# Local attention: one more empty turn between projections and transposes where two streams take turns

## Chip, cores, metric

The kernel runs on one core of a Trainium2 chip. The core's engines have instruction queues of their own and meet at semaphores: TensorE (PE in the profile; its weight loads are PEld), VectorE (DVE), ScalarE (ACT), GpSimd (POOL) and SyncE (SP), which here only issues transfers. The metric is the device time of one execution in microseconds.

## What is computed

A chain of four blocks of attention and feed-forward work over 16 batches of 256 tokens with 256 features, in single precision. The change touches one of its six stages, a two-layer transformer with windowed local attention (8 heads of 64, windows of 128 keys), run on every batch. One layer, shortened:

```
def _layer(x, wqkv, qs, ksc, wo, lg, lb, w1, b1, w2, b2):
    h = shift_token(x)                       # half of the features moved one token on
    q, k, v = split(h @ wqkv, 3)             # 512 each, to 8 heads of 64
    q = l2norm(q) * qs ; k = l2norm(k) * ksc
    q, k = rotary_xpos(q, k)
    o = local_attention(q, k, v)             # softmax over the own and the preceding window
    x = x + o @ wo
    h = layernorm(shift_token(x), lg, lb)
    a, g = split(h @ w1 + b1, 2)             # 682 each
    return x + (a * gelu(g)) @ w2 + b2
```

## The kernel before

The stage is `local` (L2135). Two streams, made by `stream(x)` (L2155), work on two batches at a time: stream 1, called L here (it leads), and stream 0, called F (it follows). Each has four of the eight PSUM banks and its own buffers. A round (`rounds`, eight of them) takes one batch of each stream through both layers, called a and b. A batch is two blocks of 128 tokens, j = 0 and 1.

Nothing schedules: every engine has a generator for each half of a layer, `pe_head`/`pe_tail`, `act_head`/`act_tail` and so on, and `by_turns` (L240) advances the two streams' generators alternately, F first. What stands between two `yield`s is a turn, and the order in which turns are emitted is the order of each engine's queue. The two streams of an engine share that queue, so an instruction that waits holds up the other stream's instructions behind it. An empty turn (a `yield` with nothing ahead of it) emits nothing; it moves the rest of its stream by one turn against the other stream.

`both` (L2567) pairs them: F does head a, tail a, head b, tail b, and L does tail a, head b, tail b and then the head a of the next round; its first head a is run alone before the rounds (`first`, called the opening head here). A head has 13 turns and a tail 7. So F's turns 1 to 7 of a head stand beside L's tail, its turns 8 to 13 beside L's turns 1 to 6 of the next head, and F's tail beside L's turns 7 to 13.

On TensorE a head is: transposes of the normalised input h (L2212); the projections to q, k and v for j = 0 and then 1 (L2220, six products each); an empty turn; transposes of the rotated queries and keys for j = 0 and 1 (L2231), which wait for VectorE's scaling (L2474); scores for j = 0 (L2242) and j = 1 (L2249, the second half in a turn of its own, which waits for VectorE's masking with maximum, L2493); transposes of the probabilities (L2265), which wait for ScalarE's exponentials (L2377); the output products (L2276 for j = 0, L2287 for j = 1), which wait for ScalarE's copies of these transposes (L2385); transposes of the output (L2295), which wait for VectorE's normalising (L2507). A tail is: output projection (L2305), token shift (L2314, L2316), transposes (L2323), three turns with two chunks each of the gated feed-forward (L2332), and its second product (L2343).

ScalarE copies PSUM to SBUF (hT L2354 and L2355, q and k L2360, v L2362, transposed q and k L2372), squares (L2365), does the exponentials and the gelu (L2408). VectorE sums the squares (L2458, then L2461), does the cosine half of the rotation (L2463), adds the sine half and scales (L2470, L2474); in the tail it multiplies the gate (L2542) and adds the residual (L2547 and what follows it). GpSimd raises the sums to the power -1/2 (L2423) and does the sine half (L2429, four products).

Of the kernel before, what the change touches and what calls it, by code (L numbers as in the profile page):

```python
# [131 lines left out]
def program(nc, a, out, nb, stages, ctx):  # L132
# [55 lines left out]
    def bank(b, n=512, parts=P):  # L188
        return psum[0:parts, b, 0:n]
# [1945 lines left out]
    def local(s):  # L2135
# [19 lines left out]
        def stream(x):  # L2155
# [36 lines left out]
            def free(eng, k, i, use):  # L2192

                eng.wait_ge(b[k].free, b[k].n(s, i, use))

            def ready(eng, k, i, use):

                eng.wait_ge(b[k].ready, b[k].n(s, i, use) + 1)

            def taken(eng, k, i, use):  # L2200

                eng.wait_ge(b[k].free, b[k].n(s, i, use) + 1)

            def pe_head(pe, i, l):
# [10 lines left out]
                for j in range(NT):  # L2216
# [5 lines left out]
                        ins.then_inc(b[c].ready, 1)  # L2222
                    yield
                yield
                for j in range(NT):
                    pe.wait_ge(scaled_l.ready, scaled_l.n(s, i, f"{j}{L}") + 1)
                    for c, n in ((2, "tq"), (3, "tk")):
                        free(pe, c, i, f"{n}{j}{L}")
                        src = turned[j][:, c - 2].rearrange("p h d -> p (h d)")
                        for m in range(NI):  # L2230
                            ins = pe.transpose(psum[:, c0 + c, m * P:(m + 1) * P], src[:, m * P:(m + 1) * P], ident)  # L2231
                        ins.then_inc(b[c].ready, 1)
                    yield
# [115 lines left out]
            def act_head(act, i, l):  # L2349
# [7 lines left out]
                for j in range(NT):  # L2357
# [8 lines left out]
                                   ACT.Square).then_inc(sq_l.ready, 1)  # L2366
                    yield
                yield
                for j in range(NT):
                    for c, n, dst in ((2, "tq", qT), (3, "tk", kT)):  # L2370
                        ready(act, c, i, f"{n}{j}{L}")
                        act.activation(dst[:, :, j * P:(j + 1) * P], bank(c0 + c).rearrange("p (a b) -> p a b", a=NI), ACT.Copy).then_inc(b[c].free, 1)  # L2372
                    yield
# [40 lines left out]
            def pool_head(pool, i, l):  # L2414
                L = l
                if l == "a":
                    f.ln_power(pool, s, i)
                yield
                yield
                yield  # L2420
                for j in range(NT):
                    pool.wait_ge(ssq_l.ready, ssq_l.n(s, i, f"{j}{L}") + 1)
                    pool.tensor_tensor(rn[:, j, :], ssq[:, j, :], minus_half[:, 0:2 * WH], ALU.pow).then_inc(rn_l.ready, 1)  # L2423

                    for c in range(2):
                        taken(pool, c, i, f"{'qk'[c]}{j}{L}")
                        n = "qk"[c]
                        for a_, b_ in ((slice(0, HALF), slice(HALF, WD)), (slice(HALF, WD), slice(0, HALF))):
                            ins = pool.tensor_tensor(other[j][:, c, :, a_], qk[j][:, c, :, b_],  # L2429
                                                     sin["ab".index(l)][n][:, j, a_].unsqueeze(1).broadcast_to([P, WH, HALF]), ALU.mult)  # L2430
                    ins.then_inc(other_l.ready, 1)
                    yield
                for _ in range(8):
                    yield

            def pool_tail(pool, i, l):
# [8 lines left out]
            def dve_head(dve, i, l):  # L2445
# [9 lines left out]
                def turn(j):  # L2455

                    dve.wait_ge(sq_l.ready, sq_l.n(s, i, f"{j}{L}") + 1)
                    dve.tensor_reduce(ssq[:, j, :], other[j].rearrange("p a b c -> p (a b) c"), AXIS_X, ALU.add).then_inc(dve_steps, step.one())  # L2458
                    dve.wait_ge(dve_steps, step.done)

                    dve.tensor_scalar(ssq[:, j, :], ssq[:, j, :], 1e-24, None, ALU.max).then_inc(ssq_l.ready, 1)  # L2461
                    for c, n in enumerate("qk"):
                        dve.tensor_tensor(turned[j][:, c], qk[j][:, c],  # L2463
                                          cos["ab".index(l)][n][:, j].unsqueeze(1).broadcast_to([P, WH, WD]), ALU.mult).then_inc(dve_steps, step.one())

                def scale(j):
                    dve.wait_ge(other_l.ready, other_l.n(s, i, f"{j}{L}") + 1)
                    dve.wait_ge(dve_steps, step.done)
                    flat = turned[j].rearrange("p a b c -> p (a b c)")
                    dve.tensor_tensor(flat, flat, other[j].rearrange("p a b c -> p (a b c)"), ALU.add).then_inc(rot_l.ready, 1)  # L2470
                    dve.wait_ge(rot_l.ready, rot_l.n(s, i, f"{j}{L}") + 1)
                    dve.wait_ge(rn_l.ready, rn_l.n(s, i, f"{j}{L}") + 1)
                    t16 = turned[j].rearrange("p a b c -> p (a b) c")
                    dve.tensor_tensor(t16, t16, rn[:, j, :].unsqueeze(2).broadcast_to([P, 2 * WH, WD]), ALU.mult).then_inc(scaled_l.ready, 1)  # L2474

                turn(0)
                yield
                turn(1)
                scale(0)
                yield  # L2480
                scale(1)
# [300 lines left out]
```

## Time and profile before

| | us |
|---|---|
| median of 3 runs (lowest to highest) | 6089.03 (6077.76 to 6096.35) |
| profiled execution, its own time | 6072.0 |
| its span, first to last instruction | 6070.1 |
| local attention, 1776 to 3836 us of the span | 2060 |
| one round in it (129.16 + 123.42) | 252.58 |
| TensorE busy in the span | 4893.0 |

A row of the timeline has the start in microseconds from the span's beginning, the time from the first start to the last end of the merged instructions, the engine, the line, the operation, output and input with their shapes, the count, and in brackets the idle time ahead of it with the engine and line that ended it.
### The profile page before, as it was taken

To read this page: it belongs to the slowest core of one execution; us is meant where nothing else is said; L and a number is where in the kernel's file an instruction comes from. 1 tells how busy PE (TensorE), PEld (TensorE's weight loads), DVE (VectorE), ACT (ScalarE), POOL (GpSimd) and SP (SyncE) were. 2 spreads that over 40 slices of the span, in tenths; PEclk is the share of its full clock that TensorE was granted. 3 is DMA by queue.
4 is the path that set the end of the run, shared out by engine and by line. 5 is a ranking of instruction groups with operands and counts; after the bars stand their busy time and mean duration, and the time that the engine had idled before them with its cause. 6 is when DMAs were issued, how large, how long until landed. Compare 5 with 4: busy or idle time off the path is not lost.

```text
span 6070.1 us, 67493 instructions
## 1 busy us (share of the span) xinstructions
PE 4893.0 (81%) x22786; PEld 3768.0 (62%) x22786; DVE 2514.5 (41%) x5876; ACT 2077.1 (34%) x4170; POOL 1019.2 (17%) x854
## 2 busy tenths in 40 slices
PE   6877778777678888888888888788777788869997
PEld 4656656566556666666666666567655577757665
DVE  3565565655433433434344343344433233342113
ACT  3444344443334444434444343222222233312221
POOL 1222121211111212112121121000000001013004
PEclk7888888888778889898898988777778878869999
DMA  2000000000100000000000000100000100111113
GB/s 89 1 1 1 1 1 1 1 1 0 65 4 1 1 1 1 1 1 1 1 1 1 1 1 1 52 2 2 1 0 0 44 3 2 64 40 63 46 46 101
DMA packets 73691, 97.53 MB, mean 16 GB/s; under 512 B 7900, under 2 KB 62192, under 8 KB 73328
## 3 DMA queue, kind: packets, MB, share of 16 engines
q1 hardware_dynamic: 63504, 74.08, 3.7%
q0 software_dynamic: 6144, 16.79, 0.9%
q10 hardware_dynamic: 3808, 3.67, 0.2%
q8 instruction: 130, 2.13, 0.1%
q14 instruction: 105, 0.86, 0.0%
HBM read 63.31 MB, written 31.20 MB: 16 GB/s over the span
## 4 chain that ended last, share of the span: by engine, by line
issue 49%; PE 31%; POOL 9%; DVE 8%; ACT 2%; DMA 0%; POOLq 0%; SPq 0%; ACTq 0%; DVEq 0%; another core or an unknown queue 0%
PE psum L481 4%; PE psum L1484 4%; POOL arena L2014 3%; PE psum L461 3%; POOL arena L2429 3%; PE psum L472 3%; PE psum L2332 2%; PE psum L1499 2%; PE psum L499 1%; DVE small L673 1%; PE psum L1456 1%; DVE arena L676 1%; PE psum L2343 1%; POOL arena L1625 1%; PE psum L445 1%
## 5 line engine op out<-in xcount | busy, mean ns | idle before, releaser
L472 PE MATMUL psum<-consts,arena 128*77 128x128 f32 x1536 | 299.3, 361 | 381.0 <-ACT arena L593 272.7
L472 PEld LDWEIGHTS psum<-consts,arena 128*77 128x77 f32 x1536 | 242.7, 200 | 422.9 <-ACT arena L593 296.9
L2220 PE MATMUL psum<-arena,hT 128*128 128x512 f32 x768 | 375.6, 643 | 63.2 <-ACT hT L2355 63.2
L2332 PE MATMUL psum<-arena 128*128 128x256 f32 (+1 forms) x1536 | 402.0, 421 | 29.8 <-ACT arena L2399 29.8
L481 PEld LDWEIGHTS psum<-arena 77*128 77x128 f32 x3072 | 381.9, 203 | 16.9 <-issue 10.5
L370 POOL TENSOR_TENSOR rstd<-variance,minus_half 128x2 f32<-128x2 f32 x128 | 91.0, 711 | 1773.9 <-DVE variance L356 1773.9
L2332 PEld LDWEIGHTS psum<-arena 128*128 128x128 f32 (+1 forms) x1536 | 300.5, 202 | 125.0 <-issue 60.2
L481 PE MATMUL psum<-arena 77*128 77x17 f32 x3072 | 372.9, 269 | 2.3 <-ACT arena L593 2.3
L2014 POOL TENSOR_TENSOR arena<-arena 128x1024 f32<-128x1024 f32 x128 | 245.2, 1935 | 404.6 <-ACT arena L1950 329.8
L2423 POOL TENSOR_TENSOR small<-small,minus_half 128x16 f32<-128x16 f32 x64 | 209.6, 3274 | 608.7 <-DVE small L2461 608.7
L585 ACT ACTIVATE arena<-arena 128x1232 f32<-128x1232 f32 x96 | 118.1, 1230 | 564.6 <-DVE arena L676 564.6
L2377 ACT ACTIVATE arena<-arena,small 128x256 f32<-128x256 f32 (+1 forms) x512 | 225.1, 442 | 235.8 <-DVE small L2499 235.8
L2220 PEld LDWEIGHTS psum<-arena,hT 128*128 128x128 f32 x768 | 155.6, 210 | 241.8 <-issue 237.0
L593 ACT ACTIVATE arena<-psum 77x512 f32<-77x512 f32 x384 | 216.3, 588 | 247.7 <-PE psum L472 247.4
L461 PE MATMUL psum<-arena 128*128 128x308 f32 x768 | 271.4, 506 | 23.5 <-DVE arena L676 17.5
L613 POOL TENSOR_TENSOR arena<-arena,consts 128x616 f32<-128x616 f32 x96 | 129.1, 1366 | 877.6 <-ACT arena L556 558.2
L1484 PE MATMUL psum<-arena 128*128 x568 | 267.0, 593 | 0.0
L1861 PE MATMUL psum<-hT,arena 128*128 128x256 f32 x1024 | 241.2, 391 | 0.9 <-DVE arena L2031 0.9
L461 PEld LDWEIGHTS psum<-arena 128*128 128x128 f32 x768 | 169.2, 230 | 88.7 <-issue 35.0
L1861 PEld LDWEIGHTS psum<-hT,arena 128*128 128x128 f32 x1024 | 201.2, 200 | 29.6 <-DVE arena L2031 1.3
L2542 DVE SCALAR_TENSOR_TENSOR arena<-psum,cols,arena 128x256 f32<-128x256 f32 x192 | 88.7, 480 | 305.5 <-ACT arena L2408 160.5
L2507 DVE TENSOR_TENSOR arena<-psum,small 128x512 f32<-128x512 f32 x64 | 44.3, 692 | 407.9 <-PE psum L2276 236.5
(287 smaller groups left out, 9870.9 us busy)
## 6 DMA issues: line engine op xcount, KB each, us to landing
arena<-L_sorted SPq DMA_DIRECT2D x71, 128.0 KB, 2.1
L_sorted_out<-arena SPq DMA_DIRECT2D x71, 128.0 KB, 1.7
L_sorted<-arena SPq DMA_DIRECT2D x8, 1024.0 KB, 11.3
arena<-in_ctx SPq DMA_DIRECT2D x64, 77.0 KB
arena<-in_L3f_g SPq DMA_DIRECT2D x9, 512.0 KB, 8.7
arena<-in_L3f_u SPq DMA_DIRECT2D x9, 512.0 KB, 8.9
arena<-in_L3f_d SPq DMA_DIRECT2D x9, 512.0 KB, 9.5
out<-X SPq DMA_DIRECT2D x16, 256.0 KB, 2.5
```

Source lines behind the costliest of these rows:

```text
L461: ins = pe.matmul(psum[:, c0 + g, 0:GRP * S2], QT[:, k, j * P:(j + 1) * P], Kd[:, g * GRP:(g + 1) * GRP, :].rearrange("p h k -> p (h k)"), ...
L472: ins = pe.transpose(psum[0:S2, c0 + g % 2, q * P:(q + 1) * P], Pj[j][:, g * GRP + q, :], ident)
L481: ins = pe.matmul(psum[:, c0 + 2, hh * (HD + 1):(hh + 1) * (HD + 1)], PT[:, hh, :], V[:, hh, :], start=True, stop=True)
L593: act.activation(PT[:, g * GRP:(g + 1) * GRP, :].rearrange("p a b -> p (a b)"), bank(c0 + g % 2, parts=S2), ACT.Copy).then_inc(b.free, 1)
L1484: ins = pe.matmul(bank(b), slotsT[t % 2][:, k, :], arena[:, bass.ds(at + (q * KD + k) * FF3, FF3)], start=k == 0, stop=k == KD - 1)
L1861: ins = pe.matmul(psum[:, b, q * TOK:(q + 1) * TOK], wt[n][:, k, m * P:(m + 1) * P], hT[:, k, :], start=k == 0, stop=k == KD - 1)
L2014: pool.tensor_tensor(S[hh], x, y, ALU.add).then_inc(S_l.ready, 1)
L2220: ins = pe.matmul(bank(c0 + c), hT[:, k, j * P:(j + 1) * P], wt["wqkv"][:, k, c * INNER:(c + 1) * INNER], start=k == 0, stop=k == KD - 1)
L2332: ins = pe.matmul(psum[0:M, c0 + c, 0:TOK], wt["w1"][:, k, at + m * P:at + m * P + M], hsT[:, k, :], start=k == 0, stop=k == KD - 1)
L2377: ins = act.activation(Pj[j][:, hh, :], Pj[j][:, hh, :], ACT.Exp, scale=QK_SCALE, bias=nmax[:, j, hh:hh + 1], accum_out=den[:, j, hh:hh + 1])
L2423: pool.tensor_tensor(rn[:, j, :], ssq[:, j, :], minus_half[:, 0:2 * WH], ALU.pow).then_inc(rn_l.ready, 1)
L2429: ins = pool.tensor_tensor(other[j][:, c, :, a_], qk[j][:, c, :, b_], sin["ab".index(l)][n][:, j, a_].unsqueeze(1).broadcast_to([P, WH, HA ...
```

## The change

All four generators of a head get one empty turn more: TensorE and ScalarE two empty turns between the projections and the transposes of queries and keys instead of one, GpSimd nine at the end instead of eight. On VectorE the turn is put between `turn(1)` (sum of squares and cosine half for j = 1) and `scale(0)` (sine half and scaling for j = 0). A head then has 14 turns: F's turns 8 to 14 stand beside L's turns 1 to 7, and F's tail beside L's turns 8 to 14.

```
@@ pe_head
                         ins.then_inc(b[c].ready, 1)
                     yield
                 yield
+                yield
                 for j in range(NT):
                     pe.wait_ge(scaled_l.ready, scaled_l.n(s, i, f"{j}{L}") + 1)
@@ act_head
                                    ACT.Square).then_inc(sq_l.ready, 1)
                     yield
                 yield
+                yield
                 for j in range(NT):
                     for c, n, dst in ((2, "tq", qT), (3, "tk", kT)):
@@ pool_head
-                for _ in range(8):
+                for _ in range(9):
                     yield
@@ dve_head
                 turn(0)
                 yield
                 turn(1)
+                yield
                 scale(0)
                 yield
                 scale(1)
```

Line numbers of the changed kernel are one higher on TensorE behind L2224, two higher on ScalarE and GpSimd, and two or three higher on VectorE.

TensorE's queue, from L's gating chunks 2 to 5 to F's scores for j = 0. Before:

```order
L2332 MATMUL psum<-arena 128x256 x2
...
L2231 MATMUL psum<-consts,arena 128x128 x8
...
L2332 MATMUL psum<-arena 128x256 x2
...
L2332 MATMUL psum<-arena 42x256 x2
...
L2231 MATMUL psum<-consts,arena 128x128 x4
...
L2343 MATMUL psum<-arena 128x256 x12
...
L2242 MATMUL psum<-arena 128x128 x8
```

After:

```order
L2333 MATMUL psum<-arena 42x256 x2
...
L2232 MATMUL psum<-consts,arena 128x128 x8
...
L2344 MATMUL psum<-arena 128x256 x12
...
L2232 MATMUL psum<-consts,arena 128x128 x4
...
L2243 MATMUL psum<-arena 128x128 x8
```

F's transposes for j = 0 (L2231, L2232 after) now stand behind L's last gating chunk (the rows with 42) instead of ahead of the last two, and those for j = 1 behind L's second feed-forward product (L2344) instead of ahead of it; F's scores follow them directly.

TensorE's queue, from F's scores for j = 1 to F's second output product (L2287, L2288 after), with L's transposes of h (L2212) and L's projections (L2220) in between. Before:

```order
L2249 MATMUL psum<-arena 128x256 x4
...
L2212 MATMUL psum<-consts,h1 128x128 x4
...
L2265 MATMUL psum<-consts,arena 128x128 x4
...
L2220 MATMUL psum<-arena,hT1 128x512 x6
...
L2276 MATMUL psum<-arena 128x64 x8
...
L2265 MATMUL psum<-consts,arena 128x128 x12
...
L2220 MATMUL psum<-arena,hT1 128x512 x4
...
L2287 MATMUL psum<-arena 128x64 x16
```

After:

```order
L2212 MATMUL psum<-consts,h1 128x128 x4
...
L2250 MATMUL psum<-arena 128x256 x4
...
L2220 MATMUL psum<-arena,hT1 128x512 x6
...
L2266 MATMUL psum<-consts,arena 128x128 x4
...
L2220 MATMUL psum<-arena,hT1 128x512 x2
...
L2277 MATMUL psum<-arena 128x64 x8
...
L2266 MATMUL psum<-consts,arena 128x128 x12
...
L2288 MATMUL psum<-arena 128x64 x16
```

L's transposes of h now come ahead of the last four of F's scores, L's first projection ahead of F's first probability transposes, and L's second projection ahead of F's first output product instead of between the probability transposes for j = 1 and the second output product.

VectorE's queue, from F's first output normalising (L2507, L2510 after) to L's scaling. Before:

```order
L2507 TENSOR_TENSOR arena<-psum,small 128x512
...
L2458 TENSOR_REDUCE small<-arena 128x16
L2461 TENSOR_SCALAR small<-small 128x16
L2463 TENSOR_TENSOR arena<-arena 128x512 x2
...
L2507 TENSOR_TENSOR arena<-psum,small 128x512
...
L2458 TENSOR_REDUCE small<-arena 128x16
L2461 TENSOR_SCALAR small<-small 128x16
L2463 TENSOR_TENSOR arena<-arena 128x512 x2
L2470 TENSOR_TENSOR arena<-arena 128x1024
L2474 TENSOR_TENSOR arena<-arena,small 128x1024
```

After:

```order
L2460 TENSOR_REDUCE small<-arena 128x16
L2463 TENSOR_SCALAR small<-small 128x16
L2465 TENSOR_TENSOR arena<-arena 128x512 x2
...
L2510 TENSOR_TENSOR arena<-psum,small 128x512
...
L2460 TENSOR_REDUCE small<-arena 128x16
L2463 TENSOR_SCALAR small<-small 128x16
L2465 TENSOR_TENSOR arena<-arena 128x512 x2
...
L2510 TENSOR_TENSOR arena<-psum,small 128x512
L2472 TENSOR_TENSOR arena<-arena 128x1024
L2476 TENSOR_TENSOR arena<-arena,small 128x1024
```

L's sums and rotations for j = 0 and 1 have each moved ahead of one of F's normalisings, and L's scaling for j = 0 now follows the second normalising directly. In the same way F's first scaling (L2470, L2474) has moved behind VectorE's products for L's gating chunks 2 and 3. On ScalarE the copy of L's hT now stands between F's two sets of exponentials instead of behind both, and L's copies for each projection ahead of F's copies of the probability transposes instead of behind them. GpSimd's queue is the same.

## Rows read from the trace of the kernel before

**Rows 1.** Table by stretch: microseconds, busy PE, PEld, DVE, ACT, POOL, clock, transfers.
```profile
1776.00:3836.00 2060.00, 1734.38 (x8134) 1274.62 (x8134) 815.39 (x2530) 806.09 (x2033) 431.48 (x370) 0.88 0.01 1
2727.64:2856.80 129.16, 107.70 (x509) 78.87 (x507) 53.11 (x165) 50.38 (x127) 27.54 (x24) 0.88 0.00 1
2856.80:2980.22 123.42, 107.30 (x508) 78.95 (x509) 47.80 (x148) 50.50 (x127) 26.14 (x22) 0.90 0.00 1
```

**Rows 2.** TensorE's waits in the stage: for whom, total us, times, longest us.
```profile
PE psum L2231 <- DVE arena L2474: 119.7, 36, 7.7
PE psum L2220 <- ACT hT L2355: 63.2, 16, 5.0
```

**Rows 3.** Timeline of TensorE in the b period.
```profile
2740.42 7.07 PE L2332 MATMUL psum<-arena 128*128 128x256 f32 x32
2749.92 1.09 PE L2231 MATMUL psum<-consts,arena 128*128 128x128 f32 x8 [2.43 <-DVE arena L2474]
2750.85 5.38 PE L2332 MATMUL psum<-arena 128*128 128x256 f32 x16
...
2778.03 7.31 PE L2220 MATMUL psum<-arena,hT 128*128 128x512 f32 x12 [4.95 <-ACT hT L2355]
...
2788.70 5.32 PE L2220 MATMUL psum<-arena,hT 128*128 128x512 f32 x12
...
2803.54 1.97 PE L2231 MATMUL psum<-consts,arena 128*128 128x128 f32 x8 [4.56 <-DVE arena L2474]
...
2810.68 1.04 PE L2231 MATMUL psum<-consts,arena 128*128 128x128 f32 x8
```

**Rows 4.** Timeline of TensorE in the a period: F's scores and L's first projection.
```profile
2893.25 1.27 PE L2242 MATMUL psum<-arena 64*128 64x128 f32 x13
...
2904.78 7.09 PE L2220 MATMUL psum<-arena,hT 128*128 128x512 f32 x12 [3.49 <-ACT hT L2355]
```

**Rows 5.** Timeline of VectorE in the b period.
```profile
2747.31 1.23 DVE L2470 TENSOR_TENSOR arena<-arena 128x1024 f32<-128x1024 f32 x1
...
2749.71 0.87 DVE L2542 SCALAR_TENSOR_TENSOR arena<-psum,cols,arena 128x256 f32<-128x256 f32 x2
...
2763.07 0.69 DVE L2547 TENSOR_TENSOR arena<-psum,arena 128x512 f32<-128x512 f32 x1 [6.23 <-PE psum L2343]
...
2765.25 0.29 DVE L2493 CUSTOM_DVE_ANT_0 arena<-psum,consts 128x128 f32<-128x128 f32 x1
...
2767.31 0.75 DVE L351 BATCH_NORM_STATS2 stats<-X 128x6 f32 x2
...
2770.12 0.42 DVE L2493 CUSTOM_DVE_ANT_0 arena<-psum,consts 128x256 f32<-128x256 f32 x1
...
2798.18 1.21 DVE L2458 TENSOR_REDUCE small<-arena 128x16 f32<-128x1024 f32 x1
...
2800.92 1.23 DVE L2470 TENSOR_TENSOR arena<-arena 128x1024 f32<-128x1024 f32 x1
```

**Rows 6.** Timeline of ScalarE in the b period: exponentials and the copy of hT.
```profile
2767.34 0.40 ACT L2377 ACTIVATE arena<-arena,small 128x128 f32<-128x128 f32 x1 [8.10 <-DVE small L2499]
...
2773.33 0.51 ACT L2377 ACTIVATE arena<-arena,small 128x256 f32<-128x256 f32 x1 [2.81 <-DVE small L2499]
...
2777.28 0.36 ACT L2354 ACTIVATE hT<-psum 128x256 f32<-128x256 f32 x1
```

**Rows 7.** Timeline of TensorE in the opening head, which runs alone.
```profile
1815.33 2.43 PE L2242 MATMUL psum<-arena 64*128 64x128 f32 x13 [0.78 <-ACT arena L2372]
...
1837.35 4.82 PE L2287 MATMUL psum<-arena 128*128 128x64 f32 x32 [0.78 <-ACT arena L2385]
```

**Rows 8.** Table by stretch: opening head's scores, L's projection, L's first transposes.
```profile
1815.00:1825.00 10.00, 9.67 (x40) 7.97 (x40) 5.26 (x41) 3.95 (x20) 0.00 (x0) 0.50 0.00 0
2778.00:2782.00 4.00, 3.96 (x5) 1.84 (x6) 0.00 (x0) 1.02 (x3) 0.00 (x0) 0.51 0.00 0
2804.00:2809.20 5.20, 5.20 (x18) 4.40 (x17) 2.45 (x2) 1.19 (x2) 2.04 (x3) 0.50 0.00 0
```

More of the change, by code:

```diff
@@ L2224, in pe_head @@
                 yield
+                yield
                 for j in range(NT):
@@ L2368, in act_head @@
                 yield
+                yield
                 for j in range(NT):
@@ L2432, in pool_head @@
                     yield
-                for _ in range(8):
+                for _ in range(9):
                     yield
@@ L2478, in dve_head @@
                 turn(1)
+                yield
                 scale(0)
```

## The prediction

> **What bounds the kernel now.** I read first the table of busy times by stretch. The stage that the diff touches, the local attention, is 2060 us of the 6070, and in it TensorE is busy for 1734 us, VectorE, the next, for 815 [rows 1]. In that stage TensorE is idle or slow only where its queue stands at a wait, so the list of its waits is the next view: the longest total is 119.7 us at the transposes of queries and keys (L2231) for VectorE's scaling (L2474), and the second 63.2 us at the projections (L2220) for ScalarE's copy of hT [rows 2]. The timeline then tells where these lie. One round of two batches is two periods: stream F does layer b while stream L ends b and begins the next a (2727.64 to 2856.80 us), then F does layer a while L ends a and begins b (to 2980.22) [rows 1]. I call them the b and the a period; the loop repeats them to within a few tenths of a microsecond, so I cost one of each. The reader is to see in the rows of TensorE four waits in the first 76 us of the b period: 2.43 us before F's first transposes, 4.95 before L's projections, 4.56 before L's first transposes, and between them slow matmuls [rows 3].
>
> **What the change does to the order.** It adds no instruction and no wait; an empty turn costs nothing. All that can count is who stands behind whom in four queues. In the opening head, which one stream runs alone, nothing moves. In the pairing of F's second half with L's head nothing moves either: the extra turn shifts both alike. So only the stretch from L's gating chunks to L's second transposes changes, and I walk through it once.
>
> **F's transposes behind the last gating chunks.** Now TensorE waits 2.43 us at F's first transposes because VectorE has to do F's second rotation and the scaling (two operations of 1.22 us) first, and then runs chunks 4 and 5 in 5.38 us where 32 such matmuls before the wait took 7.07, that is 3.5 for 16 [rows 3]. After, chunks 4 and 5 follow chunks 2 and 3 directly. Their banks come free in time: VectorE multiplies chunks 2 and 3 (0.87 us) ahead of the scaling that began at 2747.31, so at 2748.2, and TensorE writes the first of these banks only after four matmuls (0.9 us from 2747.3) [rows 3, 5]. The scaling ends at about 2747.3 + 0.9 + 2.5 = 2750.7, and TensorE asks for it at 2747.3 + 3.5 = 2750.8: covered, but by 0.1 us only. If that cover fails by some tenths, it costs these tenths. The gain is 2.43 + 1.9 = 4.3 us. What is late next are the scores: nothing stands any more between F's second transposes and them, so they wait for ScalarE's two copies. The opening head has this wait uncovered, at 0.78 us [rows 7]. The scores start 4.3 - 0.8 = 3.5 us earlier, in both periods alike.
>
> **L's projections ahead of F's probabilities.** Before, ScalarE ran F's two sets of exponentials in a row and copied hT only after them, so TensorE stood 4.95 us [rows 3, 6]. After, the copy stands between the two sets. I follow the chain in the b period. L's last product now comes ahead of F's second transposes (0.9 us), so VectorE's epilogue begins at 2763.07 - 4.3 - 0.9 = 2757.9. The epilogue lasts 2.2 us, L's layer norm, which now comes ahead of the first masking, 2.8, and that masking with its maximum 2.1 [rows 5]: 2765.0. The first exponentials take 3.2 us (2767.34 to 2.81 before 2773.33), the hT copies 0.75 [rows 6]: L's first projection starts at 2768.9 instead of 2778.03, 9.1 us earlier. F's last scores and L's transposes of h lie inside that wait and cost nothing. In the a period L's norm is no part of it: the scores start at 2893.25 - 3.5 = 2889.8, the first masking behind their first 1.3 us, and 2.1 + 3.2 + 0.75 later the projection, at 2897.2 instead of 2904.78: 7.5 us earlier [rows 4 to 6]. I let the first projection take what it takes now, 7.3 us, since a wait of 2 us is left ahead of it; at full clock it is 5.3 as in the second one [rows 3].
>
> **What follows, and what it gives back.** F's eight probability transposes now come after the projection; eight take 1.04 us at full clock [rows 3], less the overlap with what follows, 0.9. F's second output product loses the projection that covered ScalarE's four copies; uncovered, that wait was 0.78 us in the opening head [rows 7]. So this product starts 9.1 - 0.9 - 0.8 = 7.4 us earlier in the b period, 7.5 - 1.7 = 5.8 in the a period.
>
> **L's first transposes.** Now VectorE, after F's second normalising, still has L's second reduction and rotation to do before the scaling: 2798.18 to 2800.92, 2.74 us, and all of it lies in TensorE's wait of 4.56 [rows 3, 5]. After, these stand ahead of the normalising, in time in which VectorE is idle. The wait becomes 4.56 - 2.74 = 1.8 us, the start 10.1 and 8.5 us earlier. From these transposes to the second ones it is 7.14 us now, with TensorE at half clock [rows 3, 8]; a shorter wait may give back up to half of that, and I count 0.6. A period gains 10.7 (b) or 9.1 (a).
>
> **The sum.** There are eight a periods; of the eight b periods the last has no next head of L, so that only its first step gains, 3.5. So 8 x 9.1 + 7 x 10.7 + 3.5 = 151 us, against the profiled execution's 6072.0 us: 5921. That execution is 17 us below the median of the runs, 6089.0, so I forecast 6089 - 151 = **5938 us**. (Differences under 0.3%, 18 us, can't be told from none.)
>
> **What the clock could take.** The rows on it: while TensorE had stood for 4.95 us, the projection behind it began at a granted clock of 0.51, the lower level of 1.2 GHz; and in the opening head the stretch from the scores on, which begins with the 0.78 us wait, stayed at 0.50 for ten microseconds although TensorE was busy for 9.67 of them [rows 7, 8]. So it doesn't always rise once matmuls run, and after the change the waits around the scores (0.8, 0.5, 1.2 and 2 us) lie closer together than now. The Trainium skill, "TensorE: Matmul & The Clock Gate", section "A second HAM failure mode: psum-queue depth-cycling", speaks against the change here: it tells of a kernel whose matrix engine paused briefly between groups of matmuls, so that its clock went up and down and throughput was lost at each return. By that rule the second rival holds and the time is its 5989 us; the opening head's row leans that way, while the second projection of now, after shorter gaps, runs at 5.3 us and leans against it.
>
> **Rivals.**
> - *The clock holds everywhere* (no wait over 2 us is left in this stretch): the projection takes 5.3 instead of 7.3, and 0.6 more comes back at L's transposes, 2.6 a period: 5938 - 15 x 2.6 = 5899. Against it: the 2.43 us wait of now is already followed by slow matmuls.
> - *The clock stays low through L's first projection*: 12 matmuls at twice 0.43 us are 10.3 us, 3.0 to 3.4 more than I count: 5938 + 51 = 5989. For it the opening head.
> - *L's transposes wait as long as now*, because VectorE's scaling, which runs while GpSimd multiplies for the second half, slows GpSimd or is itself late: 15 x 2.7 = 41, 5979. Against it: GpSimd's work for the first half then has some 5 us of slack behind F's output products.
> - *Slower*: the place is the whole stretch from F's scores to L's second transposes. At full clock it holds 28.7 us of matmuls, of which I count 2.6 us of loss. Each further microsecond of it at 1.2 GHz costs another, so the 10 us gained are gone once 41 us are needed, at a mean granted clock below 0.70 (the opening head's scores had 0.50). At 0.65 it is 44 us, 3 more than before: 6089 + 15 x 3 = 6134.
> - *It doesn't do what it says*, because the waits moved are re-formed one place on: 6089. The order of instructions speaks against that.
>
> **Chances.** Forecast 0.62, with a range of its own of 5920 to 5960; clock holds 0.12; slow projection 0.13; transposes wait 0.06; slower 0.04; nothing 0.03. The two slow ones of the faster cases reach to 5989, the fast one to 5899: a range of 5899 to 5990 leaves out the last two and the fringe of the others. Faster by over 0.3%: the first four, 0.93; within: 0.03; slower: 0.04.
>
> **What would show it.** In the changed kernel's trace the wait at the transposes for VectorE's scaling should fall from 119.7 to some 40 us (11 of them in the opening head, 1.8 a period), that at the projections from 63.2 to about 30, a new wait of 0.8 for ScalarE's copies should stand ahead of the scores and ahead of the second output product, and a round should last about 233 us instead of 252.6. It would be wrong if the projection behind the hT copy starts less than 6 us earlier, if the new waits exceed 2 us, or if the granted clock between F's scores and L's second transposes is under 0.70.

## The result and the profile after

The changed kernel takes **5949.97 us** (median of 4 runs, 5937.42 to 5953.2) where the kernel before, run beside it, takes 6083.4 (4 runs, 6069.35 to 6096.35): a ratio of 0.9771 (95% interval 0.9755 to 0.9786), 133 us faster. The forecast was 5938, in a range of 5899 to 5990.

The table by stretch, columns as in [rows 1]. First the local attention from its first transposes of h to the end of its last second feed-forward product (L2343, L2344 after), and F's scores to L's second transposes in the b period, both before; then the changed kernel's stage, its b period, its a period, the same stretch of the b period, and L's first projection in it.

```profile
1784.00:3828.40 2044.40, 1732.92 (x8128) 1273.85 (x8128) 804.43 (x2486) 805.41 (x2030) 429.30 (x367) 0.88 0.00 1
2762.87:2810.68 47.81, 36.25 (x165) 25.93 (x164) 20.39 (x66) 18.64 (x52) 13.07 (x11) 0.79 0.00 1
```

```profile
1780.40:3687.00 1906.60, 1702.99 (x8128) 1248.79 (x8128) 815.90 (x2487) 802.68 (x2030) 450.03 (x367) 0.91 0.00 1
2663.75:2783.56 119.81, 105.23 (x510) 76.81 (x508) 53.72 (x165) 50.29 (x127) 28.89 (x24) 0.91 0.01 1
2783.56:2899.26 115.70, 106.81 (x509) 78.11 (x509) 48.69 (x148) 50.28 (x127) 27.52 (x22) 0.91 0.00 1
2695.74:2737.59 41.85, 35.37 (x164) 24.93 (x165) 19.51 (x64) 19.80 (x53) 13.71 (x11) 0.84 0.00 1
2704.95:2712.13 7.18, 7.18 (x13) 3.13 (x14) 0.00 (x0) 4.99 (x18) 0.00 (x0) 0.73 0.00 0
```

The stage is 137.8 us shorter in the profiles, and that is the whole gain: 133 between the medians. A round is 235.51 us instead of 252.58 [rows 1]. TensorE's busy time in the stage fell by 30 us with the same instructions: the clock rose from 0.88 to 0.91. So some 108 us are waits that are gone, and 30 are matmuls that run faster. VectorE's busy time rose by 11.5 us and GpSimd's by 20.7, with the same work; part of that comes back below.

TensorE's waits from 1776 to 3720 us after the change, against [rows 2]:

```profile
PE psum L2232 <- DVE arena L2476: 48.7, 17, 7.8
...
PE psum L2220 <- ACT hT L2356: 23.1, 16, 1.5
```

The wait for VectorE's scaling fell from 119.7 us to 48.7 and happens 17 times instead of 36: F's transposes no longer wait, L's still do. That for hT fell from 63.2 to 23.1.

TensorE's timeline in the changed b period, against [rows 3]:

```profile
2676.53 10.65 PE L2333 MATMUL psum<-arena 128*128 128x256 f32 x48
2687.11 1.09 PE L2232 MATMUL psum<-consts,arena 128*128 128x128 f32 x8
...
2695.74 1.37 PE L2243 MATMUL psum<-arena 64*128 64x128 f32 x13 [0.74 <-ACT arena L2374]
...
2704.95 7.34 PE L2220 MATMUL psum<-arena,hT 128*128 128x512 f32 x12 [1.46 <-ACT hT L2356]
...
2722.65 3.79 PE L2288 MATMUL psum<-arena 128*128 128x64 f32 x32 [0.81 <-ACT arena L2387]
...
2730.39 1.97 PE L2232 MATMUL psum<-consts,arena 128*128 128x128 f32 x8 [2.52 <-DVE arena L2476]
2732.14 5.61 PE L2306 MATMUL psum<-arena 128*128 128x256 f32 x16
2737.59 1.04 PE L2232 MATMUL psum<-consts,arena 128*128 128x128 f32 x8
```

Two small waits for ScalarE's copies, 0.74 and 0.81 us, are new in the periods. In the a period the wait of 2.52 us is the same, but the products behind it run faster:

```profile
2849.20 1.97 PE L2232 MATMUL psum<-consts,arena 128*128 128x128 f32 x8 [2.52 <-DVE arena L2476]
2850.96 4.24 PE L2306 MATMUL psum<-arena 128*128 128x256 f32 x16
```

The same steps counted from F's transposes of h, which open the period (us), from these timelines and their counterparts of before and of the a period:

| step | b before | b after | earlier | a before | a after | earlier |
|---|---|---|---|---|---|---|
| F's first scores | 35.23 | 31.99 | 3.24 | 36.45 | 33.29 | 3.16 |
| L's first projection | 50.39 | 41.20 | 9.19 | 47.98 | 40.44 | 7.54 |
| F's second output product | 66.21 | 58.90 | 7.31 | 63.58 | 57.90 | 5.68 |
| L's first transposes | 75.90 | 66.64 | 9.26 | 73.26 | 65.64 | 7.62 |
| L's second transposes | 83.04 | 73.84 | 9.20 | 80.29 | 71.48 | 8.81 |
| end of the period | 129.16 | 119.81 | 9.35 | 123.42 | 115.70 | 7.72 |

### The profile page after: what moved, and what is told of

Read it like the earlier page. It is cut to its first block, busy times and chain, and to the rows that moved or that the text cites. A ratio compares the mean times of both kernels' runs of the same rounds, so it can differ in the third digit from the quotient of the medians.

```text
span 5949.9 us, 67493 instructions
## 1 busy us (share of the span) xinstructions
PE 4878.8 (82%) x22786; PEld 3752.8 (63%) x22786; DVE 2526.1 (42%) x5876; ACT 2074.6 (35%) x4170; POOL 1039.3 (17%) x854
## 4 chain that ended last, share of the span: by engine, by line
issue 47%; PE 32%; POOL 10%; DVE 8%; ACT 2%; DMA 0%; POOLq 0%; SPq 0%; ACTq 0%; DVEq 0%; another core or an unknown queue 0%
PE psum L481 4%; PE psum L1484 4%; POOL arena L2014 3%; POOL arena L2431 3%; PE psum L461 3%; PE psum L472 3%; PE psum L2333 2%; PE psum L1499 2%; PE psum L499 1%; DVE small L673 1%; PE psum L1456 1%; DVE arena L676 1%; PE psum L2344 1%; POOL arena L1625 1%; PE psum L445 1%
## 5 line engine op out<-in xcount | busy, mean ns | idle before, releaser
L2333 PE MATMUL psum<-arena 128*128 128x256 f32 (+1 forms) x1536 | 386.0, 410 | 22.2 <-ACT arena L2401 22.2
L2220 PE MATMUL psum<-arena,hT 128*128 128x512 f32 x768 | 371.2, 637 | 23.1 <-ACT hT L2356 23.1
L2425 POOL TENSOR_TENSOR small<-small,minus_half 128x16 f32<-128x16 f32 x64 | 209.5, 3274 | 459.3 <-DVE small L2463 459.3
L2220 PEld LDWEIGHTS psum<-arena,hT 128*128 128x128 f32 x768 | 153.1, 207 | 203.3 <-issue 200.3
L2431 POOL TENSOR_TENSOR arena<-arena 128x256 f32<-128x256 f32 x256 | 209.8, 848 | 0.0
```

The lines of the kernel that those rows point to most:

```text
L2220: ins = pe.matmul(bank(c0 + c), hT[:, k, j * P:(j + 1) * P], wt["wqkv"][:, k, c * INNER:(c + 1) * INNER], start=k == 0, stop=k == KD - 1)
L2333: ins = pe.matmul(psum[0:M, c0 + c, 0:TOK], wt["w1"][:, k, at + m * P:at + m * P + M], hsT[:, k, :], start=k == 0, stop=k == KD - 1)
```

## The experiments

Each kernel was timed beside the kernel before (medians of 6080.71 to 6093.16 us). Beside the median I give the stage in the profile, with the ends it has in the table by stretch: 2044 us before, 1907 after. The diffs go against the changed kernel, save the first, which goes against the kernel before. In them `x` is 1 in stream L and 0 in stream F.

### e1_vector_alone: VectorE's empty turn alone

```
@@ dve_head, against the kernel before
                 turn(1)
+                yield
                 scale(0)
```

> VectorE's part of the change alone: the extra turn between the second rotation and the first scaling, and nothing on TensorE, ScalarE and GpSimd. Theory (the gain is in TensorE's and ScalarE's order, and VectorE's part only lets it through): L's first transposes start some 2 us earlier a period, since L's second reduction still waits for its projection, which TensorE does late; F's first transposes 0.9 us later, and in the b period L's layer norm of 2.8 us now stands ahead of F's first masking with nothing won for it. Sum about 7 x 2 us lost, 8 x 0.7 us gained: 6070 to 6110, no change or a little slower. Rival (VectorE's order is the change, because the wait for VectorE was the largest in the profile): the wait of 119.7 us falls below 60 and the time to 5950 to 6000.

Measured: **6128.11 us** (6117.81 to 6135.88), ratio 1.0058 (1.0038 to 1.0079); stage 2094. Slower, by 35 us, and 18 above the range I expected. TensorE's waits in the stage, and its b period:

```profile
PE psum L2231 <- DVE arena L2474: 135.1, 50, 7.8
...
PE psum L2249 <- DVE small L2494: 48.9, 31, 4.0
```

```profile
2769.28 1.71 PE L2231 MATMUL psum<-consts,arena 128*128 128x128 f32 x8 [3.13 <-DVE arena L2474]
2770.79 4.84 PE L2332 MATMUL psum<-arena 128*128 128x256 f32 x16
2778.75 1.09 PE L2231 MATMUL psum<-consts,arena 128*128 128x128 f32 x8 [3.12 <-DVE arena L2474]
```

And VectorE there:

```profile
2767.92 1.23 DVE L2474 TENSOR_TENSOR arena<-arena,small 128x1024 f32<-128x1024 f32 x1
2773.81 0.48 DVE L2543 SCALAR_TENSOR_TENSOR arena<-psum,cols,arena 128x256 f32<-128x256 f32 x1 [4.66 <-PE psum L2332]
...
2776.15 1.21 DVE L2470 TENSOR_TENSOR arena<-arena 128x1024 f32<-128x1024 f32 x1
```

The first transposes now wait 3.13 us instead of 2.43, and the second transposes have a wait of their own. VectorE's second rotation and scaling stand behind the products for chunks 4 and 5, and TensorE makes those chunks only after F's first transposes, which themselves wait for the first scaling. VectorE idles 4.66 us for a chunk, and TensorE then waits for VectorE. F's scores come 5.6 us later in this period, where I had counted 0.9 at F's transposes. The scores' second part then waits for the masking, which stands behind L's layer norm: 48.9 us in the stage, at most 4.0 at a time, against 29.3 and 1.2 before. L's first transposes do wait less, 1.81 us instead of 4.56, but that doesn't make up for it. So VectorE's order alone is not the change, and it costs where TensorE's order does not match it.

### e2_without_vector: the change without VectorE's turn

```
@@ dve_head
                 turn(1)
-                yield
                 scale(0)
```

> The change without VectorE's part: the extra turn on TensorE, ScalarE and GpSimd alone. Theory: L's projections still start early (1.5 us earlier than after the change in the b period, since the first masking is not behind L's layer norm), but the wait at L's first transposes goes back to about 4.5 us (2.0 more a period), and F's gating chunks 4 and 5 wait for banks that VectorE frees only after the scaling (about 2 us more a period). Against the changed kernel 7 x 2.5 + 8 x 4 = 50 us more: about 6000. Rival (VectorE's order is the change): within 20 us of the kernel before, 6065 to 6105.

Measured: **6041.52 us** (6039.57 to 6044.76), ratio 0.992 (0.9904 to 0.9937); stage 2005. TensorE's waits in the stage and L's first transposes in the b period:

```profile
PE psum L2232 <- DVE arena L2476: 79.0, 17, 7.7
...
PE psum L2333 <- DVE arena L2544: 30.2, 16, 2.1
```

```profile
2780.09 1.96 PE L2232 MATMUL psum<-consts,arena 128*128 128x128 f32 x8 [4.56 <-DVE arena L2476]
```

L's first transposes wait 4.56 us, the very number of [rows 3], and the chunks, which now follow each other at once, wait up to 2.1 us for VectorE's products, which stand behind the scaling. The time is some 40 us above what I expected. Beside the two waits I counted, TensorE waits longer at the transposes of h (43.6 us in the stage, 24.2 in the changed kernel) and at the second feed-forward product (13.0 against 0.7). The two parts do not add: +50 us of stage for VectorE alone, -39 for the rest, -138 together. The gain is that the queues agree.

### e3_f_turn_later: F's empty turn behind its transposes, L's as in the change

```
@@ pe_head; act_head and dve_head alike
                 yield
-                yield
+                if x:
+                    yield
                 for j in range(NT):
...
                     yield
+                if not x:
+                    yield
```

> The changed kernel with F's extra turn behind its transposes of queries and keys instead of ahead of them, on all engines; L's is left. F's first transposes stand again between L's gating chunks 3 and 4, its second ones ahead of L's second product, which covers the copies again. Theory: the scores start 3.2 us later, which the trace gives for this step, and everything behind follows: 16 x 3.2 = 51 us more than after the change, 6001. Rival (that gain is given back behind the scores, at the exponentials and the hT copy, which end later anyway): under 15 us more, 5950 to 5965.

Measured: **5996.62 us** (5992.74 to 6002.89), ratio 0.9845 (0.9828 to 0.9862); stage 1970. The b period:

```profile
2710.81 1.09 PE L2233 MATMUL psum<-consts,arena 128*128 128x128 f32 x8 [2.43 <-DVE arena L2482]
```

The wait of 2.43 us ahead of F's transposes is back. This part of the change is worth 63 us of stage, 47 by the medians; I expected 51 (16 x 3.2).

### e11_l_turn_first: L's empty turn at the head's start, F's as in the change

```
@@ pe_head; act_head and dve_head alike
                 yield
+                if x:
+                    yield
                 free(pe, 3, i, "T" + L)
...
                 yield
-                yield
+                if not x:
+                    yield
                 for j in range(NT):
```

> The changed kernel with L's extra turn ahead of its transposes of h instead of behind its projections, on all engines; F's is left. L's projections stand again where they stood before the change (the first beside F's first probability transposes, the second between F's last ones and its second output product), and VectorE does L's second sum and rotation again behind F's second normalising. Theory (the gain has two halves, F's transposes and L's projections): only F's half is left, 3.2 us a period, 8 x 3.2 + 8 x 3.2 = 51 us, 6035 to 6050, and the waits for hT and at L's first transposes are back at some 5 and 4.5 us. Rival (L's half is worth little alone, since the exponentials end early once the scores are early): below 5990.

Measured: **6032.05 us** (6020.72 to 6036.04), ratio 0.9917 (0.99 to 0.9933); stage 1988. TensorE's waits in the stage:

```profile
PE psum L2235 <- DVE arena L2484: 79.5, 17, 7.7
PE psum L2222 <- ACT hT L2361: 50.3, 16, 3.5
```

F's half of the change alone takes 56 us off the stage, 51 off the median, 3 us past the range I expected; both waits of L's half are there again (4.56 and up to 3.5 us). Seen from either side F's half is worth 56 to 63 us of stage, and L's 75 to 81.

### e4_few_products: GpSimd's sine products of L's second block cut short

This kernel leaves out the sine half of the rotation for seven of eight heads, in L's j = 1, to take GpSimd's work from beside VectorE's scaling.

```
@@ pool_head
+                            if x and j:
+                                ins = pool.tensor_tensor(other[j][:, c, 0:1, a_], qk[j][:, c, 0:1, b_],
+                                                         sin["ab".index(l)][n][:, j, a_].unsqueeze(1).broadcast_to([P, 1, HALF]), ALU.mult)
+                                continue
                             ins = pool.tensor_tensor(other[j][:, c, :, a_], qk[j][:, c, :, b_],
```

> The changed kernel with GpSimd's four products for the second half of stream L cut to one head of eight each, so that the sine half of seven heads is left out there. Theory (VectorE's scaling and GpSimd's products slow each other): VectorE's two operations ahead of L's first transposes take 1.23 and 1.22 us as elsewhere instead of 1.52 and 1.62, TensorE's wait there falls from 2.52 to 1.8 us, 15 x 0.7 = 10 us less: about 5939. Rival (the two are late for another reason, such as the normalising ahead of them): they keep 1.5 and 1.6 us, the wait stays at 2.5 us and the time at 5950.

Measured: **5929.31 us** (5918.45 to 5941.79), ratio 0.9742 (0.9723 to 0.976); stage 1887. VectorE's rotation and scaling for L's j = 0, first in the changed kernel, then here:

```profile
2727.08 1.52 DVE L2472 TENSOR_TENSOR arena<-arena 128x1024 f32<-128x1024 f32 x1
2728.63 1.62 DVE L2476 TENSOR_TENSOR arena<-arena,small 128x1024 f32<-128x1024 f32 x1
```

```profile
2713.54 1.22 DVE L2476 TENSOR_TENSOR arena<-arena 128x1024 f32<-128x1024 f32 x1
2714.80 1.23 DVE L2480 TENSOR_TENSOR arena<-arena,small 128x1024 f32<-128x1024 f32 x1
```

GpSimd's four products for L's j = 0 and then j = 1 in the changed kernel, and the shortened ones for j = 1 here:

```profile
2718.65 2.78 POOL L2431 TENSOR_TENSOR arena<-arena 128x256 f32<-128x256 f32 x4
...
2725.43 3.75 POOL L2431 TENSOR_TENSOR arena<-arena 128x256 f32<-128x256 f32 x4
```

```profile
2711.90 0.88 POOL L2432 TENSOR_TENSOR arena<-arena 128x32 f32<-128x32 f32 x4
```

And TensorE here, at L's first transposes in the b period and the products behind them:

```profile
2716.15 1.97 PE L2232 MATMUL psum<-consts,arena 128*128 128x128 f32 x8 [1.81 <-DVE arena L2480]
2717.91 4.30 PE L2306 MATMUL psum<-arena 128*128 128x256 f32 x16
```

While GpSimd multiplies, VectorE's two operations take 1.52 and 1.62 us instead of 1.22 and 1.23, and GpSimd's four products 3.75 instead of 2.78. A single product of GpSimd takes 0.72 us, and all of its loss lies in one of the four: in the changed kernel the fourth, and in the kernel before, where the loss is smaller, the first:

```profile
2727.48 1.70 POOL L2431 TENSOR_TENSOR arena<-arena 128x256 f32<-128x256 f32 x1
```

```profile
2802.92 1.07 POOL L2429 TENSOR_TENSOR arena<-arena 128x256 f32<-128x256 f32 x1
```

The starts and ends read as if the two engines took turns. In the changed kernel the fourth product began while VectorE's first operation ran, and ended 0.58 us after it; VectorE's second began while that product ran, and ended 1.08 us after it. So it is in all 30 of VectorE's operations of these two lines that begin beside a running product (they end 1.08 or 1.09 us after it), and in all 32 products that begin beside one of these operations (0.57 to 0.59). In the kernel before VectorE always began first, and all 128 of its operations kept their 1.22 us. So what delays the scaling here is that the change makes it start in the middle of GpSimd's products.

With GpSimd out of the way, the wait at L's first transposes is 1.81 us instead of 2.52, what the prediction had counted (1.8); in five of the 15 periods it is 1.27 to 1.35. In sum these waits fall by 14.7 us, of the 20 by which the stage is shorter. Behind the wait shown the products took 4.30 us instead of 5.61, but that is not so in every period: from L's first to its second transposes it is 6.2 us in the mean of the b periods (7.2 in the changed kernel), and 6.2 in that of the a periods too (5.6).

The Trainium skill, "GPSIMD Engine Reference", section "8. Key points", says that GpSimd shares its interfaces to SBUF with VectorE and that they contend where VectorE's instruction has two inputs in SBUF. The runs agree, and give the size here: 0.3 to 0.4 us on 1.22 for VectorE, and 0.97 on 2.78 for GpSimd's four products.

### e8_scale_earlier: L's first scaling ahead of F's second normalising on VectorE

```
@@ dve_head
                 turn(1)
-                yield
+                if not x:
+                    yield
                 scale(0)
                 yield
+                if x:
+                    yield
                 scale(1)
```

> The changed kernel with one move on VectorE: L's first scaling stands ahead of F's second normalising (where VectorE is idle for 3.0 us) instead of behind it. Theory (the 2.52 us wait at L's first transposes is VectorE's normalising and two slowed operations in a row): the wait goes to about 0.2 us, F's second normalising is not later, 15 x 2.3 = 35 us less, and up to 15 x 1.7 more where TensorE keeps its clock behind it: 5890 to 5915. Rival (the wait comes back one place on, at F's second normalising or at L's second transposes for the second scaling): 5935 to 5955.

Measured: **5884.98 us** (5880.1 to 5891.8), ratio 0.9674 (0.9657 to 0.969); stage 1845. L's transposes in the b period on TensorE, and in the list of waits what is left of theirs in the stage:

```profile
2701.53 1.04 PE L2232 MATMUL psum<-consts,arena 128*128 128x128 f32 x8
2702.40 3.62 PE L2306 MATMUL psum<-arena 128*128 128x256 f32 x16
2705.86 1.04 PE L2232 MATMUL psum<-consts,arena 128*128 128x128 f32 x8
```

```profile
PE psum L2232 <- DVE arena L2476: 11.1, 2, 7.7
```

The wait of 2.52 us is gone; only the opening head's 11.1 us are left. From the first to the second transposes it is now 4.33 us instead of 7.20: the products in between take 3.62 instead of 5.61. The table by stretch over these products tells their granted clock, in the changed kernel's b period, in its a period, and here:

```profile
2732.14:2737.59 5.45, 5.45 (x17) 4.41 (x17) 0.51 (x1) 0.60 (x1) 0.00 (x0) 0.63 0.00 0
```

```profile
2850.96:2855.04 4.08, 4.08 (x17) 3.44 (x17) 0.51 (x1) 0.60 (x1) 0.00 (x0) 0.85 0.02 4
```

```profile
2702.40:2705.86 3.46, 3.46 (x19) 3.00 (x18) 2.45 (x2) 0.90 (x2) 0.00 (x0) 1.00 0.00 0
```

It is 0.63 and 0.85 behind the same wait of 2.52 us, and 1.00 here behind none. So the length of the last wait alone does not set how long the products behind it stay slow; in four of the eight a periods of this kernel they take 4.2 to 4.4 us with no wait ahead of them. In sum over the 15 periods the waits give 37.6 us and the matmuls between L's transposes some 24, 2.9 in each b period and 0.5 in the mean of the a periods: together the 62 of the stage. I expected 35 to 60, and 65 came.

### e5_copy_earlier: L's copy of hT ahead of F's first exponentials on ScalarE

```
@@ act_head
                 L = l
-                yield
+                if not x:
+                    yield
                 ready(act, 3, i, "T" + L)
...
                 yield
+                if x:
+                    yield
                 for j in range(NT):
```

> The changed kernel with one move on ScalarE: L's copy of hT stands ahead of F's first set of exponentials instead of between the two sets. Theory (TensorE's 1.5 us at L's first projection are the exponentials ahead of that copy, and the half clock behind it comes of that wait): the projection starts 1.5 to 2.2 us earlier a period and, if the clock holds, takes 5.3 instead of 7.2 us: 15 x 1.5 = 22 to 15 x 4 = 60 us less, 5890 to 5928. Rival (F's exponentials come 1.3 us later, behind a load of their function table, and what follows waits for them, or the projection stays at half clock and waits for ScalarE's copies behind the second set): within 10 us of the changed kernel, 5940 to 5960.

Measured: **5923.82 us** (5919.01 to 5925.55), ratio 0.9734 (0.9718 to 0.975); stage 1882. L's first projection in the b period on TensorE, and from the list of waits a new one in the stage:

```profile
2691.06 6.93 PE L2220 MATMUL psum<-arena,hT 128*128 128x512 f32 x12
```

```profile
PE psum L2220 <- ACT arena L2364: 12.1, 8, 1.5
```

The wait for hT is gone. It gave 26 us, the low end of what I expected: in the b period the projection starts only 0.4 us earlier, behind scores that run more slowly (3.78 us for their last part, 2.65 in the changed kernel), and still runs slowly itself (6.93 us); in the a period it starts 1.7 us earlier and takes 5.42, but its successor waits 1.5 us for ScalarE's copies of the projection, which now stand behind the exponentials.

### e9_copy_and_scale: both edits above

```
@@ act_head: as in e5_copy_earlier
@@ dve_head: as in e8_scale_earlier
```

> Both moves together. Theory: the two waits lie one behind the other on TensorE and share no resource, so the gains add: 57 to 110 us less than the changed kernel, 5840 to 5893. Rival (the earlier projection makes VectorE's and GpSimd's chain to L's first transposes the limit again): no faster than the better one of the two alone.

Measured: **5878.56 us** (5870.21 to 5886.91), ratio 0.9659 (0.964 to 0.9678); stage 1828. In the stage the two nearly add (25 and 62 singly, 78 together), in the medians they do not (26 and 65, 71 together). Outside the stage the profiles differ in a part that no edit touches, the attention of the last block. The table by stretch for it, before, after, and here:

```profile
4843.30:5351.40 508.10, 437.36 (x2396) 370.45 (x2396) 165.03 (x272) 154.50 (x272) 48.06 (x46) 0.82 0.09 29
```

```profile
4702.10:5230.10 528.00, 458.39 (x2396) 386.00 (x2396) 165.02 (x272) 154.66 (x272) 48.08 (x46) 0.78 0.09 28
```

```profile
4624.00:5163.00 539.00, 468.67 (x2396) 394.73 (x2396) 165.73 (x274) 155.46 (x272) 48.16 (x46) 0.76 0.08 28
```

The same matmuls are busy for 437, 458 and 469 us there, at a granted clock of 0.82, 0.78 and 0.76. Over the eleven profiles this part differs by 30 us, with no order by kernel that I can see, while the other stages agree to some 6. So a span can hide 20 us of a stage's gain, and does so in the two profiles of before and after: their spans differ by 120 us, the stage by 138.

### e10_exp_later: e9_copy_and_scale, and F's second exponentials behind L's first copies

```
@@ act_head, on top of e9_copy_and_scale
                 for j in range(NT):
+                    if j and not x:
+                        yield
                     act.wait_ge(nmax_l.ready, nmax_l.n(s, i, f"{j}{L}") + 1)
...
                     ins.then_inc(E_l.ready, 1)
-                    yield
+                    if x or not j:
+                        yield
```

> The kernel with both moves (ScalarE's copy of hT earlier, VectorE's scaling earlier) and one more: F's second set of exponentials stands behind L's copies for its first projection instead of ahead of them. Theory (what is left of the earlier projection's gain in the a period is a wait of 1.52 us at the second projection for those copies): that wait goes, 8 x 1.5 = 12 to 15 x 1.5 = 22 us less than with both moves: 5855 to 5868. Rival (the exponentials now hold up F's copies of its probability transposes, and the output products wait for these): 5870 to 5890.

Measured: **5860.18 us** (5847.84 to 5866.64), ratio 0.963 (0.9612 to 0.9648); stage 1822. F's first output product in the b period on TensorE, and its row in the list of waits:

```profile
2677.34 2.00 PE L2277 MATMUL psum<-arena 128*128 128x64 f32 x16 [0.49 <-ACT arena L2393]
```

```profile
PE psum L2277 <- ACT arena L2393: 15.8, 17, 4.4
```

The second projection's wait of e5_copy_earlier is no longer in the list; in its place F's first output product waits 0.49 us for its copies. Of the 18 us between its median and that of e9_copy_and_scale the stage shows 6; the attention of the last block is 17 us shorter in its profile (4615.8 to 5137.2 us of the span), so most of the difference is likely not this edit's. It is the fastest version: 223 us less than the kernel before.

## Why the prediction was right, and by how much it was off

**What bounds the kernel** held: the gain lies in the stage where TensorE stood at the two waits of [rows 2], and nowhere else.

**F's transposes** came as worked out. The wait of 2.43 us is gone, chunks 2 to 5 run as 48 matmuls in 10.65 us, and the new wait is 0.74 us (0.8 counted). The scores come 3.2 us earlier instead of 3.5. The cover that was counted at 0.1 us held, by 0.5 (the scaling ends at 2686.6 us, TensorE comes to the transposes at 2687.1); where it is taken away (e1_vector_alone, e2_without_vector) it is TensorE or VectorE that stands.

**L's projections** came within 0.1 us: 9.19 and 7.54 earlier against 9.1 and 7.5. The first took 7.34 and 7.11 us (7.3 counted), with 1.46 and 1.53 of waiting ahead of it where I counted 2. **F's second output product**: 7.31 and 5.68 against 7.4 and 5.8.

**L's first transposes** are the mis-sized term. They come 9.26 and 7.62 us earlier, not 10.1 and 8.5, since the wait is 2.52 us and not 1.8. I took VectorE's scaling at 1.23 us an operation, as [rows 5] show it, and left what runs beside it in its new place to a rival. In VectorE's groups all 64 scalings, before and after:

```profile
L2474 DVE TENSOR_TENSOR arena<-arena,small 128x1024 f32<-128x1024 f32 x64 | 78.4, 1225 | 2.2
```

```profile
L2476 DVE TENSOR_TENSOR arena<-arena,small 128x1024 f32<-128x1024 f32 x64 | 84.4, 1319 | 2.2
```

The mean rose by 94 ns, that of the operation ahead of it (L2470, L2472) by 63; the means hide that 49 of 64 are unchanged and 15 of each, one a period, took 1.46 to 1.63 us. e4_few_products shows the cause. The third rival had named this very overlap with a price of 2.7 us a period; it was real at a quarter of that, 0.7.

**The clock behind that wait.** I counted 0.6 us a period back between L's first and second transposes, 9 in all, and some 10 came, but not as I had it: nothing in the b periods (7.20 us, 7.14 before) and 1.3 in the mean of the a periods, behind the same wait of 2.52 us. That this term fits in the sum is luck.

**The a period's tail** I put at nothing, since no order changes behind L's second transposes. Seven of the eight a periods lost 1.1 us there. In the one that starts at 2783.56 us the waits ahead are as before, but the last part of L's scores took 3.68 us instead of 2.49 and the gating chunks behind it 6.63 instead of 5.55, at a granted clock of 0.52 over ten microseconds (2863 to 2873) where it had been 0.66 (2945 to 2955). So this is TensorE's clock again, in a place where the order did not change; why it is lower there the runs do not show.

**The sum**: a periods gained a mean of 8.4 us (9.1 counted), b periods 9.2 (10.7), and the ends 6 instead of 3.5: 137.8 against 151. Of these 13 us some 10.5 are already missing at L's first transposes, and 6 are lost in the a periods' tails; the ends and the clock term give 3 back. The 13 are about the 12 by which the forecast was too low; two smaller differences cancel: the median of before was 6 us lower beside the changed kernel than in the runs that I started from, and the gain between the medians is 4 less than the stage's.

**The rivals.** *The clock holds* fell: the first projection ran at a granted clock of 0.73 after a wait of 1.46 us, and took over 7 us in 13 of the 15 periods. *The clock stays low* did not come either, 5950 against 5989: over the stretch from F's scores to L's second transposes in the b period it rose from 0.79 to 0.84, and was far above the 0.70 at which *slower* begins. The rule of the Trainium skill that the prediction weighed ("TensorE: Matmul & The Clock Gate", section "A second HAM failure mode: psum-queue depth-cycling"), that short pauses between groups of matmuls cost throughput at each return of the clock, agrees in part with what stands behind single waits here (0.73 behind 1.46 us; but in the first and the last a period the projection took 5.4 us behind as long a wait), but its result, 5989, did not come: what the shorter waits saved outweighed that they lie closer together. Of the signs, the wait for the scaling fell to 48.7 us and not to some 40, that for hT to 23.1 and not to about 30, and a round lasts 235.5 instead of 233. *It doesn't do what it says* fell, though e1_vector_alone shows that one of its four parts alone does re-form the waits, and worse.

**Open** is why the last block's attention runs at another clock from one execution to the next; that was not tried. Open too is what sets how long matmuls stay slow behind a wait, since equal waits were followed by different clocks.

## What to carry to other kernels

Where in-order queues are paired by turns, walk the new order through every engine's queue: the same empty turn on one engine alone made this kernel slower, on all four it made it 2% faster. Price a moved instruction by what runs beside it in its new place, above all VectorE's two-input operations beside GpSimd's, and ask which of the two begins first. And price a wait of TensorE by the wait and the slow matmuls behind it: in e8_scale_earlier 38 us of waits took 24 us of slow matmuls with them, unevenly from period to period.

## What the runs showed of the hardware

Where one of VectorE's rotations or scalings (128x1024, both inputs in SBUF) and a GpSimd product meet in time, the one that begins second takes longer. In the changed kernel VectorE's operations ended 1.08 us after the product they began beside, and so took 1.46 to 1.63 us instead of 1.22; GpSimd's 128x256 products ended 0.58 us after the operation they began beside, and took 1.07 to 1.80 instead of 0.72. GpSimd's power on 128x16 (L2425, 3.27 us) does not do this: in e8_scale_earlier all 64 of VectorE's operations of this kind that begin beside it keep their 1.22 us. Behind equal waits of 2.52 us TensorE ran the same 16 matmuls in 5.61 us (granted clock 0.63) in the b period and in 4.24 (0.85) in the a period; with no wait they took 3.62 (1.00) in the b period of e8_scale_earlier.
